# Hybrid network on eight cores: weight mixing placed elsewhere in grouped attention, and extra products on the matrix engine

**Profile.** One profiled execution on the slowest core, in us unless ns is written; L12 is line 12 of the kernel. 1 busy time (PEld: TensorE's weight loads), 2 busy tenths in 40 slices (PEclk: granted clock), 3 DMA queues, 4 the chain that ended last, 5 costly groups with the idle time before them and its releaser, 6 DMA issues. The chain is left out here.

```text
span 1603.7 us, 29722 instructions; the slowest of 8 cores (1594.3 to 1603.7 us)
## 1 busy us (share of the span) xinstructions
PE 1448.6 (90%) x11703; PEld 1020.7 (64%) x11715; DVE 1049.4 (65%) x2008; ACT 851.8 (53%) x1607; POOL 352.7 (22%) x396
## 2 busy tenths in 40 slices
PE   5999999999999877779877899998998898999998
PEld 4999999999996734547531222222222687899996
DVE  4778777777665544456479788888881344765553
ACT  3777777777766510016131677777777231544452
POOL 3233223223223511214340000000000001333320
PEclk9999999999999996579985899999999999999999
DMA  3101101100000010000511000000000002222200
GB/s 104 37 11 34 41 7 34 40 8 28 1 1 1 1 47 3 3 8 1 167 62 55 1 26 27 27 26 25 4 2 1 7 1 79 81 84 85 89 32 8
DMA packets 23995, 52.15 MB, mean 33 GB/s; under 512 B 9001, under 2 KB 11561, under 8 KB 21298
## 3 DMA queue, kind: packets, MB, share of 16 engines
q1 hardware_dynamic: 23858, 50.26, 10.3%
HBM read 47.81 MB, written 2.23 MB: 31 GB/s over the span
## 5 line engine op out<-in xcount | busy, mean ns | idle before, releaser
L2017 DVE TENSOR_REDUCE ga5m_nm<-ga5m_M 128x1 f32<-128x1024 f32 x256 | 303.4, 1219 | 49.0 <-PE ga5m_M L1875 48.8
L1974 ACT ACTIVATE ga5m_pr<-ga5m_E 128x1024 f32<-128x1024 f32 x341 | 262.3, 812 | 126.6 <-PE ga5m_E L1902 126.4
L1875 PE MATMUL ga5m_M<-ga_K,ga_Q 48*128 48x512 bf16 x512 | 186.1, 425 | 19.3 <-DVE ga5m_nm L2017 16.9
L1902 PE MATMUL ga5m_E<-ga_Q,ga_K 51*128 51x512 bf16 x512 | 175.1, 402 | 22.2 <-ACT ga5m_pr L1974 22.2
L1941 PE MATMUL ga5m_O<-ga5m_pr,ga_Vx 128*32 128x256 f32 x2048 | 166.4, 411 | 0.7 <-DVE ga_AO L2033 0.5
L288 POOL TENSOR_TENSOR all_X<-all_X,at_part 128x512 f32<-128x512 f32 x64 | 82.5, 1290 | 260.4 <-ACT at_part L475 260.4
L1902 PEld LDWEIGHTS ga5m_E<-ga_Q,ga_K 51*128 51x128 bf16 x512 | 36.0, 94 | 147.2 <-ACT ga5m_pr L1974 85.7
L602 DVE CUSTOM_DVE_ANT_0 at_S<-at_S,at_cap 128x128 f32<-128x128 f32 (+7 forms) x128 | 97.3, 760 | 19.2 <-PE at_S L333 19.2
L1941 PEld LDWEIGHTS ga5m_O<-ga5m_pr,ga_Vx 128*32 128x32 f32 x2048 | 45.5, 112 | 83.3 <-issue 53.4
L483 ACT ACTIVATE at_prob<-at_S,at_nmin 128x128 f32<-128x128 f32 (+7 forms) x128 | 94.8, 740 | 1.7 <-DVE at_nmin L602 1.7
L1224 DVE TENSOR_TENSOR ff_hf<-ff_sil,ff_up 128x512 f32<-128x512 f32 (+1 forms) x56 | 36.3, 648 | 75.2 <-ACT ff_sil L1125 75.2
(11 more groups left out here) (477 smaller groups left out, 4204.0 us busy)
## 6 DMA issues: line engine op xcount, KB each, us to landing
at_raw<-in_pack SPq DMA_DIRECT2D x8, 1027.0 KB, 5.9
at_slope<-in_slopes SPq DMA_DIRECT2D x16, 512.0 KB, 4.1
at_raw_qk<-in_qk SPq DMA_DIRECT2D x16, 256.0 KB, 4.5
at_raw_vo<-in_vo SPq DMA_DIRECT2D x16, 256.0 KB, 4.4
ga_Q<-ga_qs SPq DMA_DIRECT2D x16, 192.0 KB
ga_Q<-ga5m_mpart SPq DMA_DIRECT2D x192, 1.0 KB, 1.7
at_traw<-in_gu SPq DMA_DIRECT2D x8, 256.0 KB, 3.3
s_wug<-in_ug SPq DMA_DIRECT2D x1, 2048.0 KB, 16.3
```

What stands on the lines that cost most here:

```text
L1875: mm = nc.tensor.matmul(Mb[i % 2][:, x * 512:(x + 1) * 512], Q[n % SLOTS][0:FULL, qh, slot, q0:q0 + P], K[n % SLOTS][0:FULL, x * 512:(x + ...
L1902: mm = nc.tensor.matmul(Eb[:, e % 3, :], K[n % SLOTS][rows, kt * P:(kt + 1) * P], Q[n % SLOTS][rows, qh, j % 2 * 2 + j // 2, :], start=Tru ...
L1974: nc.scalar.activation(pr[:, a % NR:a % NR + b - a, :].rearrange("p a n -> p (a n)"), Eb[:, a % 3:a % 3 + b - a, :].rearrange("p a n -> p ...
L2017: nc.vector.tensor_reduce(nm[h % 2][:, r:r + 1], Mb[i % 2][:, :], AX.X, ALU.max, negate=True).then_inc(m_read, 1)
```

**Starting point.**

| what | value |
|---|---|
| time, median of 3 runs | 1613.38 us (1612.18 to 1759.15) |
| the profiled execution's own time | 1605.49 us |
| its span, slowest of 8 cores | 1603.7 us (cores from 1594.3) |
| TensorE busy | 1448.6 us (90%) |
| VectorE busy | 1049.4 us (65%) |
| ScalarE busy | 851.8 us (53%) |
| GpSimd busy | 352.7 us (22%) |
| mean granted clock of TensorE on that core | 0.935 |
| granted clock, delta rule, 606 to 610 us | 1.00 |
| granted clock, delta rule, 614 to 696 us | 0.50 |
| start of one chunk's first `E` and of the next, at clock 0.50 | 652.46 and 653.75 us |
| TensorE's idle time ahead of an update there | 0.19 us |
| four products of 48x512 moving columns at clock 0.50, at 853.30 us | 2.16 us |
| last up eviction starts, and lasts | 841.57 us, 0.75 us |
| one down eviction (two halves of 128x256) | 2 x 0.48 us |
| granted clock, grouped attention, 884 to 892 us | 0.50 |
| granted clock, grouped attention, 1000 to 1100 us | 0.97 |
| granted clock, grouped attention, 1100 to 1200 us | 0.93 |
| VectorE's last subtraction of the early units, 128x512, at 828.63 us | 0.68 us |
| GpSimd's subtraction or addition of 128x512 in another stage, mean | 1290 ns |

**Computes.**

```python
# a chain of blocks on x of shape (2, 1024, 256); each core holds one sequence of 1024 tokens
x = x + attn_a0(ln(x)); x = x + ffn0(ln(x))
x = x + delta_rule(ln(x)); x = x + ffn0(ln(x))        # L0_attn_b: a scan over 64 chunks of 16 tokens
x = x + grouped_attention(ln(x)); x = x + ffn1(ln(x)) # L1_attn_a: 32 query heads, 8 key heads, head size 8
x = x + alibi_attention(ln(x)); x = x + ffn1(ln(x))

def step(W, kv):                                      # the scan of the delta rule
    kc, vc = kv
    z = einsum('bhsd,bhde->bhse', kc, W)
    grad = einsum('bhsd,bhse->bhde', kc, (z - vc) * inv_n)
    return (W - LR * grad, z)

# ffn1: fwht is a Walsh-Hadamard transform; the kernel puts it into the weights ("mixing")
x = fwht(x * SU_ug) / SCALE
x_up, x_gate = x @ W_up.T * (Wscale_ug[:INTER] * SCALE), x @ W_gate.T * (Wscale_ug[INTER:] * SCALE)
x = fwht(silu(x_gate) * x_up * SU_dp) / SCALE
x = x @ W_down.T * (Wscale_dp * SCALE)
```

**Patch.** The six folds of the down weights move from the feature units to the beginning of the main scope's GpSimd work. The load of the down weights moves behind the loads for the up units. The subtractions of the five late up units and of the four down units go to GpSimd. The four down units leave the stretch ahead of the main loop: their products go between the steps of the second half unit's row maxima, their evictions between its rows. A call of `spare` with count n issues n bfloat16 products of 128x128 by 128x512 whose result nobody reads: such products are put into the first half unit's rows (two each for 14 rows), into the main loop ahead of odd score tiles (those with a number under 13 in their half unit, and all odd ones near the end), and into every chunk of the delta rule (one after the read-outs, one after the updates).

```diff
--- before.py
+++ after.py
@@ -1322,7 +1322,7 @@
         xn_done, xt_done, xc_done = (s.sem(x) for x in ("xn", "xt", "xc"))
         if split:
             (Vx, wv_dram, qs, ks, K, krows, ones_rows, part, last_stored,
-             down_loads, down_in, mix_loads, mix_in, folds, folded, early) = grouped
+             mix_loads, mix_in, down_loads, down_in, early) = grouped
             XT = s.sb("XT", [P, DC, TOK])
             NV = wv_dram.shape[-1]
             wv = s.sb("wv", [P, DC, NV])
@@ -1355,10 +1355,10 @@
                 sp.dma_start(wv[:, :, :], wv_dram).then_inc(v_in, 16)
                 for rows in K:
                     sp.dma_start(rows[ones_rows, :], krows).then_inc(ones_in, 16)
+                for dst, src in mix_loads:
+                    sp.dma_start(dst, src).then_inc(mix_in, 16)
                 for dst, src in down_loads:
                     sp.dma_start(dst, src).then_inc(down_in, 16)
-                for dst, src in mix_loads:
-                    sp.dma_start(dst, src).then_inc(mix_in, 16)
 
                 for i, x in [(at - x, x) for at in range(NW + 2) for x in range(3) if 0 <= at - x < NW]:
                     g, k, m, M = unit(i)
@@ -1465,15 +1465,6 @@
                 nc.gpsimd.tensor_tensor(rstd[:, :], vare[:, :], consts["minus_half"][:, 0:GT],
                                         ALU.pow).then_inc(rstd_done, 1)
 
-            def fold(j):
-                level, x = divmod(j, 2)
-                if j == 0:
-                    pool.wait_ge(down_in, 16 * len(down_loads))
-                if x == 0 and level:
-                    pool.wait_ge(folded, 2 * level)
-                out, a, b, op = folds[level][x]
-                nc.gpsimd.tensor_tensor(out, a, b, op).then_inc(folded, 1)
-
             inverse_std(0)
             inverse_std(1)
             if split:
@@ -1492,10 +1483,6 @@
                 nc.gpsimd.tensor_tensor(out, ta[i % 2][0:M, :], tb[i % 2][0:M, :], ALU.add).then_inc(add_done, 1)
                 if i % NU == 0 and g + 2 < NG:
                     inverse_std(g + 2)
-                if split and i:
-                    fold(i - 1)
-            if split:
-                fold(NW - 1)
 
         @block.vector
         def _(dve):
@@ -1728,13 +1715,14 @@
         last_stored, down_in, mix_in, folded = (o.sem(x) for x in ("last_stored", "down_in", "mix_in", "folded"))
         mixed, mix_read, mix_high, mix_low = (o.sem(f"mix_{x}") for x in ("done", "read", "high", "low"))
         UP, DOWN = DC * (2 * FF // 512), FC * D // 512
-        MIX, EARLY = UP + DOWN, 3
-
-        def mix_place(part, j):
-            if j < UP:
-                n, ci = divmod(j, DC)
-                return w1[part][:, ci, n * 512:(n + 1) * 512]
-            return w2[part][:, 2 * (j - UP):2 * (j - UP) + 2, :].rearrange("p c n -> p (c n)")
+        EARLY = 3
+
+        def up_place(part, j):
+            n, ci = divmod(j, DC)
+            return w1[part][:, ci, n * 512:(n + 1) * 512]
+
+        def down_place(w, k):
+            return w[:, 2 * k:2 * k + 2, :].rearrange("p c n -> p (c n)")
 
         def up_terms(j):
             n, ci = divmod(j, DC)
@@ -1744,13 +1732,13 @@
             n, ci = divmod(j, DC)
             return su[:, ci:ci + 1], sc1[:, n * 512:(n + 1) * 512]
 
-        mix_units = [(up_terms(j), *up_scales(j), mix_place(0, j), mix_place(1, j)) for j in range(EARLY)]
+        mix_units = [(up_terms(j), *up_scales(j), up_place(0, j), up_place(1, j)) for j in range(EARLY)]
         Q = [o.sb(f"Q{i}", [P, 2, NQ, 512], BF16) for i in range(SLOTS)]
         K = [o.sb(f"K{i}", [P, SEQ], BF16) for i in range(SLOTS)]
         token_features(nc, name + "r", X, None, consts, [(None, io["wk1"], 64, 1), (None, io["wq1"], P, 2)],
                        io["rope1"], (Vx, io["wv1"], qs, ks, K, io["krows"],
                                       slice(EROW + FULL, EROW + FULL + 3), part, last_stored,
-                                      down_loads, down_in, mix_loads, mix_in, folds, folded,
+                                      mix_loads, mix_in, down_loads, down_in,
                                       (mix_units, mixed, mix_read, mix_high, mix_low)))
 
         with Scope(nc, name + "m") as s:
@@ -1772,7 +1760,7 @@
             Ob = s.ps("O", [P, 512])
             turned_out, cleared = s.sem("turned_out"), s.sem("cleared")
             full = [s.sb(f"full{i}", [P, 512]) for i in range(4)]
-            mix_half = s.sem("mix_half")
+            down_mixed, down_read, down_high, down_low = (s.sem(f"down_{x}") for x in ("mixed", "read", "high", "low"))
             q_in = [s.sem(f"q_in{i}") for i in range(SLOTS)]
             e_in = [s.sem(f"e_in{i}") for i in range(SLOTS)]
             m_done, m_read, split_done, max_in = s.sem("m_done"), s.sem("m_read"), s.sem("split_done"), s.sem("max_in")
@@ -1793,6 +1781,9 @@
                     at = half + 13 if half < 6 else 2 * half + 7
                     value_step.setdefault(PER * h + at, []).append((h, half // 2, half % 2))
             START, END = min(at_step), max(max(at_step), max(value_step)) + 1
+            spare_at = {e for e in range(NE) if e % 2 and (e % PER < 13 or e > NE - PER - LEAD)}
+            down_step = {-LEAD + 2 + 4 * k: k for k in range(DOWN)}
+            down_row = {("row", 1, 2 * k + 2): k for k in range(DOWN)}
             items = [x for t in range(START, END) for x in at_step.get(t, [])]
 
             groups = [(e, min(e + (2, 0, 1)[e % 3], NE)) for e in range(NE) if e % 3 != 1]
@@ -1825,7 +1816,22 @@
 
                 for i in range(2):
                     nc.gpsimd.memset(nm[i][:, :], 0.0).then_inc(cleared, 1)
-                for h in range(NH):
+                for j in range(EARLY, UP):
+                    pool.wait_ge(mix_high, j + 1)
+                    nc.gpsimd.tensor_tensor(up_place(1, j), full[j % 4][:, :], up_place(0, j).bitcast(F32),
+                                            ALU.subtract).then_inc(mix_low, 1)
+                pool.wait_ge(down_in, 16 * len(down_loads))
+                for level, pair in enumerate(folds):
+                    if level:
+                        pool.wait_ge(folded, 2 * level)
+                    for out, a, b, op in pair:
+                        nc.gpsimd.tensor_tensor(out, a, b, op).then_inc(folded, 1)
+                split(0)
+                for k in range(DOWN):
+                    pool.wait_ge(down_high, k + 1)
+                    nc.gpsimd.tensor_tensor(down_place(w2[1], k), full[k][:, :], down_place(w2[0], k).bitcast(F32),
+                                            ALU.subtract).then_inc(down_low, 1)
+                for h in range(1, NH):
                     split(h)
 
             @block.sync
@@ -1891,13 +1897,15 @@
                     kt, j = divmod(k, NQ)
                     n, b, kv, qh = place(h)
                     if e == 0:
-                        pe.wait_ge(mix_read, MIX)
+                        pe.wait_ge(down_read, 2 * DOWN)
                     if e == groups[g][0] and g >= 2:
                         pe.wait_ge(e_done, g - 1)
                     if k == 0:
                         if qh == 0:
                             pe.wait_ge(e_in[n % SLOTS], 16 * 6 * (n // SLOTS + 1))
                         pe.wait_ge(max_in, 16 * 3 * (P // BL) * (h + 1))
+                    if e in spare_at:
+                        spare(nc, Eb[:, e % 3, :], consts, 1)
                     rows = slice(EROW, EROW + FULL + 3)
                     mm = nc.tensor.matmul(Eb[:, e % 3, :], K[n % SLOTS][rows, kt * P:(kt + 1) * P],
                                           Q[n % SLOTS][rows, qh, j % 2 * 2 + j // 2, :], start=True, stop=True)
@@ -1905,27 +1913,32 @@
                         mm.then_inc(s_done, 1)
 
                 def mix(j):
-                    if j == UP:
+                    for x, (lhs, rhs) in enumerate(up_terms(j)):
+                        mm = nc.tensor.matmul(Eb[:, j % 3, :], lhs, rhs, start=(x == 0), stop=(x == DC - 1))
+                    mm.then_inc(mixed, 1)
+
+                def mix_down(k):
+                    if k == 0:
                         pe.wait_ge(folded, 2 * len(folds))
-                    if j >= 3:
-                        pe.wait_ge(mix_read, j - 2)
-                    out = Eb[:, j % 3, :]
-                    if j < UP:
-                        for x, (lhs, rhs) in enumerate(up_terms(j)):
-                            mm = nc.tensor.matmul(out, lhs, rhs, start=(x == 0), stop=(x == DC - 1))
-                    else:
-                        c = 2 * (j - UP)
-                        mm = nc.tensor.matmul(out, had[:, 2, :], wdn[:, c:c + 2, :].rearrange("p c n -> p (c n)"),
-                                              start=True, stop=True)
-                    mm.then_inc(mixed, 1)
+                        pe.wait_ge(mix_read, UP)
+                    if k >= 3:
+                        pe.wait_ge(down_read, 2 * (k - 2))
```

(68 more changed lines are left out.)

**Predicted.** Four stretches change, each bound by something else, such as TensorE and VectorE waiting for each other in the delta rule. Terms -8 - 6 - 3 - 2 - 7 = -26 us gave 1588 us, 8 times in 10 between 1572 and 1606.

**After the run.** Run time went up by 2.4%.

The changed kernel took 1668.08 us (median of 5 runs, lowest 1651.85) where the kernel before took 1613.38. The ratio is 1.0241, with a 95% interval of 1.0178 to 1.0303: about 39 us slower. The forecast was 1588 us, between 1572 and 1606. The profiled execution of the changed kernel took 1652.48 us, with spans from 1619.4 to 1650.7 us on its cores, where before they went from 1594.3 to 1603.7.

What follows compares the result with a forecast made beforehand.

Steps and rivals of the forecast that it cites:

- Spare products fall where TensorE idles before that: Main loop: spare products use TensorE's idle time before clock dips; some six dips at 1 to 1.5 us each, -7 us.
- The first rows' term: First rows of maxima: spare products bring a full clock after a slow start that delays the rows, -2 us.
- The moves' terms: Features -6 us; mixing: 7.4 us go ahead of the maxima, four down evictions (1.0 us each) come back between rows.
- the net of -3 us: Mixing: 7.4 us saved before the first maxima, less four down evictions of 1.0 us each between rows.
- The features' term: Feature stage: VectorE's remainders get faster without GpSimd's folds beside them, -6 us.
- The delta rule's term: Delta rule: spare products hold the full clock, 64 chunks save 0.14 us each, 9 less slip, plus 2 in tail: -8 us.
- The rival named in the forecast: Delta rule: spare products don't lift the clock, cost 44 us against 18 of gains: 1639 us; slower by over 2%: 0.02.

Runs made afterwards that it cites:

- the regular ones only: Kernel before plus only the main loop's spare products ahead of odd score tiles numbered under 13, none of the dense ones in the last 54 tiles: 1640.89 us, ratio 1.0186.

**Why the prediction was wrong.**

The main cause of the measured outcome is the spare products in the main loop of grouped attention. Put alone into the kernel before, they made it slower by a ratio of 1.0233 (the whole change: 1.0241), and with them alone taken out of the change it stood at 1.0017. The two ratios add up: of 1613 us, +38 and +3 make 40, and 39 were measured. Of the +3 without the main loop's products, the moves alone made -2 (ratio 0.9989) and the delta rule's products alone -8 (0.9951), so that the first rows' products come to +12 by difference. That is a difference of three ratios, each with an interval of 4 to 8 us to either side; the traces show 10.

**The step that failed: "Spare products fall where TensorE idles before that" (-7 us).** Measured +26 us in the median core's main loop (334.8 to 360.6) and +3 in the stretch just ahead of it, where the first of these products stand (31.0 to 34.2); the slowest core, which sets the time, took another 10 us in its last half unit, which ran at half clock. The timed ratio has 38 in all. The forecast took TensorE's waits for free room. TensorE was busy for 91.1 of 100 us there (1000 to 1100 us, before), and in a half unit of 22.1 us at the full clock it was idle for 2.0 us. But those are waits of 0.13 to 0.33 us and one or two longer ones (up to 1.0 us) where half units meet, a spare product holds TensorE for 0.32 us, weight load included, and it was issued behind a wait, not ahead of one. With six of them (1.9 us) the half unit took 23.9 us and TensorE was still idle for 2.0. Over the half units at the full clock 21.6 to 22.1 us became 23.0 to 23.9, and much the same with the products put behind the score tile (23.4 to 23.8).

What the products could give back was sized about right: the first thirteen half units took 293 us before, and at the lengths of the full clock they would have taken 285, so the dips of the clock cost 8 us. In the changed kernel they still cost 3 to 6, and the mean clock of the main loop rose only from 0.95 to 0.97. The price, which the forecast put at nothing, was 13 x 1.6 = 21 us in the same half units. Near the end, where every odd tile had a spare product, the last two half units took 25 us each instead of 20 to 21, and on two of the eight cores the last took 35 at half clock.

**The first rows' term had the wrong sign** ("a full clock in the first rows gives 2 more, after a slow start"). The slow start lasted through all of these rows. TensorE was busy without a break from 824 to 856 us and the clock stayed at 0.50; a row took 1.93 us instead of 1.18. Cost: 10 us up to the first exponential, by the kernel without any spare product (38.1 us) against the changed one without those of the main loop (48.0).

**The moves' terms were mis-sized, in opposite ways.** The start of the maxima came 7.1 us sooner by the stretch ahead of them (19.7 to 12.6; forecast 7.4). The four down units cost 6.7 us between the rows, not 4: at half clock two rows and a down product held TensorE for 3.82 us, where VectorE's two maxima and eviction take 3.3. So the net of -3 us was about zero. The features' term held: the stage took 36.5 us before and 30.6 in the changed kernel, forecast 6 less, and 30.4 to 30.8 in the kernel with the moves alone on the four cores that ran it at the full clock. By stages all moves together make -6 us; the timed ratio has -2, with an interval from -9 to +6.

**The delta rule's term was right, on a wrong detail.** Forecast -8 us: its spare products alone measured a ratio of 0.9951, -8 us, with an interval from -15 to -1. A chunk at the full clock took 1.21 us, not 1.15, which makes 5.3 us in the stage (84.0 to 78.7); 1.5 more came between its end and the first row maximum (155.9 to 154.4). That is 7 us; the forecast had 9 and 2 less an unsized slip. On two cores of the changed kernel, which ran the stage at a clock of 0.81, it gained nothing (83.5 us).

**The rival named in the forecast** (spare products that don't lift a half clock and so only cost) was right in kind and named for the wrong stage: it is what happened in the first rows. Its time, 1639 us, was nearer than the forecast by coincidence, as it put 44 us of loss on the delta rule, which gained 8. But it was given too little weight: the forecast left 0.02 for slower by over 2%.

**What to carry to other kernels.**

Before filler work goes to an engine for its clock, take its full price, start to next start, weight load included (0.32 us here for 512 columns, not the 0.27 estimated from half of the time at half clock), and set it against the single waits at that place, one by one; a busy share of 91% is not 9% of free room when most waits are shorter than the filler, and filler that is issued behind a wait fills none of it. Filler held a full clock where it began at one (delta rule, -8 us) and raised none where it began at half (first rows, 10 us lost); the two uses are to be tried apart. Work moved out of one stage into another pays only if that one has room: the 7 us by which the rows began sooner were spent again between the rows.

**What the hardware did that was not expected.**

- TensorE stayed at half clock while it was busy for all of 32 us, in the first rows of all eight cores of the changed kernel, with row products of 48 rows and spare products of 128 rows in turn (0.51 and 0.50 in two stretches of 16 us on one core). In the mixing just ahead of it, with float32 products of 512 columns, it had come back: 0.73 from 812 to 816 us, 1.00 from 816 to 820. The Trainium skill, "TensorE: Matmul & The Clock Gate", section "What's actually happening", has a busy TensorE return to the full clock; in these rows that wasn't so, and the measurement decides. Which difference between the products matters was not tried.
- The last half unit's output period ran at 0.50 on five of eight cores with the main loop's spare products alone and on two in the changed kernel (34.3 to 34.8 us), at 0.52 on one core with the regular ones only and on one of the change without any in the main loop (28 us), and at 0.56 on one with the products behind the score tile. In the kernel before it ran at 0.78 to 0.83 on every core of its profile (20.1 to 21.2 us). What sets it stays open.
- A level of 0.81 lay on two cores of a die through the delta rule, while the two others stood at 1.00. It undid the gain there (83.5 us instead of 78.7) and was still there on core 0 from 748 to 752 us. It isn't a matter of the spare products: in the kernel with the moves alone, which has none, four cores of one die stood at 0.81 from 710 to 736 us, and the two cores 0 and 1 of the other die from 1195 to 1220 us, while cores 2 and 3 stood at 1.00.
